# A GNN kernel on one core: eleven of 98 edge blocks of each maximum pass by one-hot products, with three adjacency tiles kept in DRAM meanwhile

## Chip, cores, metric

One core of a Trainium2 chip runs the whole program in one launch. The metric is the device time of that launch in microseconds, taken as the median over runs.

## What is computed

Four graph layers over 3125 nodes with 96 features and 50000 edges, sorted by destination: attention over edges, two "sage pool" layers, a weighted sum over edges, and 16 steps of propagation. The change is about the two pool layers. Each takes, for every node, the maximum over its incoming edges of rows of a pooled matrix:

```python
def _sage_pool_layer(x, src, dst, Wp, bp, Ws, Wn, b, n_nodes):
    m = jax.nn.relu(x @ Wp + bp)
    msgs = m[src]
    agg = jax.ops.segment_max(msgs, dst, num_segments=n_nodes)
    agg = jnp.where(jnp.isfinite(agg), agg, 0.0)
    return x @ Ws + agg @ Wn + b
```

Between the layers come a relu and an L2 norm of each row. The attention layer and the propagation use the graph as a dense matrix of edge counts, `adj`.

## The kernel before

Nodes are T = 25 tiles of P = 128 (NP = 3200); edges are NB = 98 blocks of BLK = 512. `adj` ([P, 25, 3200] f16) holds the edge counts, 160 KB of each partition, from its build to the end. The stages follow one another, each a block of five instruction streams that meet only at its end.

**Attention** (L1365) goes over 25 rows of 25 tiles, two tiles at a time. TensorE makes scores (L1438), ScalarE their exponentials, GpSimd clips them, TensorE transposes two tiles of `adj` (L1448), VectorE multiplies by them (L1537), TensorE sums the values (L1460). Six tiles are in flight. Once per row ScalarE copies the row's sums and TensorE turns them (`turn`, L1468). SyncE loads the next queries and stores rows.

**First layer** (`first_layer`) finishes the attention's residual, normalises, and makes the pooled rows (ScalarE's `pool_rows`, stored to `table` in DRAM) and the own rows (VectorE's `keep_own`), by GROUPS of 5, 5, 5, 5, 3 and 2 tiles. `second_layer` does the same work after the first pass: it gathers each node's maximum, and makes the next pooled rows.

**Edge-maximum pass** (`max_pass`), once after each of these. In steps m = 0 to 101 two jobs run beside each other:
- the maxima, four steps behind (block n = m - 4). GpSimd gathers the pooled rows of 512 edges by four indirect DMAs of 128 rows (L1613), into a ring of four buffers. TensorE transposes them (`turn_rows`, L1633). VectorE scans along the edges (L1716): the running maximum, multiplied by "same destination as the edge before" (0 or 1), which TensorE spreads over partitions from `same_all` (L1625) and ScalarE copies. TensorE transposes the result back (`turn_back`, L1672) into one of two banks, ScalarE copies it (`keep_rows`, L1792), SyncE stores it to `rows_dram`.
- the edge weights, one quarter of a tile per step: VectorE makes one-hots (`hots`, L1701 and L1703, nine operations, one step ahead), TensorE multiplies them (`lay_out`, L1643), ScalarE and VectorE keep a high and a low part (L1778, L1721), TensorE transposes pieces (L1653), ScalarE copies them (`keep_piece`, L1785), SyncE stores a tile every four steps.

The orders are written out by hand. TensorE's in one step is turn_rows, lay_out, spread_same, turn_piece, turn_back; VectorE's is scan, hots for the next step, low_part; ScalarE's is high_part, keep_same, keep_piece, keep_rows. The first pass also counts each node's edges: before every other `turn_back` from block 8 on, 25 products of one column each add up a tile of `adj` (L1664); from these sums VectorE finds each node's last edge (`find_ends`).

GpSimd's stream is this and no more:

```python
for n in range(NB):
    if n >= RING:
        pool.wait_ge(turned, n - RING + 1)
    for j in range(4):
        nc.gpsimd.indirect_dma_start(row[n % RING][:, j, :], None, table_dram,
                                     bass.IndirectOffsetOnAxis(ap=src_rows[:, 4 * n + j:4 * n + j + 1], axis=0)
                                     ).then_inc(gathered[n % RING], 16)
```

## Time and profile before

| | us |
|---|---|
| median of 3 runs | 2842.16 |
| lowest, highest | 2841.43, 2845.72 |
| the profiled execution's own time | 2850.47 |
| its span (first to last instruction) | 2848.7 |
| attention, 295 to 694 | 399 |
| first layer, 694 to 735 | 41 |
| first pass, 735.0 to 1243.3 | 508.3 |
| second layer, 1243.3 to 1305.8 | 62.5 |
| second pass, 1305.8 to 1815.5 | 509.7 |

PE is TensorE's matmuls and PEld its weight loads, DVE is VectorE, ACT ScalarE, POOL GpSimd, SP SyncE. A row of a group of instructions reads: line, engine, operation, output <- inputs, shapes, count | busy us in all, mean ns of one | idle us of the engine just before them and what ended that. A row in order of time reads: start, length, engine, line, operation, count of merged instructions, and in brackets the idle time before and its end. A row of a stretch reads: from:to, its length, then busy us with the count for PE, PEld, DVE, ACT and POOL, then TensorE's granted clock (1.00 is 2.4 GHz, 0.50 is 1.2 GHz), the DMA engines' mean busy share, and GB/s.

### The profile page before, as it was taken

Reading aid. Unit: us, or ns where it says so; the run is one execution under the profiler, and the core shown is the slowest. Engines: PE = TensorE matmul, PEld = TensorE weight load, DVE = VectorE, ACT = ScalarE, POOL = GpSimd, SP = SyncE. Lnnn points to the kernel's source line nnn. Section 1 sums busy time; section 2 is a strip of 40 time slices with the busy share of each in tenths; the row PEclk is TensorE's granted clock in tenths of the full one; section 3 lists DMA queues with packets and bytes.
Section 4 is the critical chain, followed back from the end, with each engine's and each line's share of the span. In section 5 each row is a group of like instructions: output and inputs, shape, how many; then the busy total and the mean of one; then the engine's idle time right before and its main releaser. Section 6 shows DMA issues by size and latency. Waiting matters only on the chain. (4 is left out here: it accounts for less than half of the span.)

```text
span 2848.7 us, 65295 instructions
## 1 busy us (share of the span) xinstructions
PE 2339.8 (82%) x25419; PEld 1799.3 (63%) x25419; DVE 1841.9 (65%) x5536; ACT 1217.1 (43%) x2920; POOL 1191.9 (42%) x1513
## 2 busy tenths in 40 slices
PE   6997899997777766667666666568799999999999
PEld 3222677775455544444444444358699999999998
DVE  6997799997777777747777777431344444444444
ACT  5997788886544444434444444321221111111110
POOL 2000799996577777754777777510000000000000
PEclk8999899998888888857887888569999999999999
DMA  5001100002444444453444444439300000000000
GB/s 181 1 1 31 34 13 11 13 12 57 115 122 120 120 125 113 125 109 79 123 119 119 120 120 122 113 130 333 117 2 2 2 2 2 2 2 2 2 2 18
DMA packets 236510, 201.85 MB, mean 71 GB/s; under 512 B 183975, under 2 KB 200418, under 8 KB 235912
## 3 DMA queue, kind: packets, MB, share of 16 engines
q1 hardware_dynamic: 205588, 154.10, 19.6%
q0 software_dynamic: 27072, 42.23, 6.0%
q8 instruction: 206, 3.38, 0.5%
q10 hardware_dynamic: 3540, 1.30, 0.2%
q14 instruction: 104, 0.85, 0.1%
HBM read 102.05 MB, written 97.85 MB: 70 GB/s over the span
## 5 line engine op out<-in xcount | busy, mean ns | idle before, releaser
L1613 POOL DMA_INDIRECT max_row<-table,max_src_rows x784 | 748.3, 954 | 308.7 <-issue 236.5
L2171 PE MATMUL prop<-g,adj 128*128 128x192 f16 x9216 | 770.2, 246 | 7.1 <-PEq L1842 7.1
L2171 PEld LDWEIGHTS prop<-g,adj 128*128 128x128 f16 x9216 | 759.1, 98 | 14.8 <-issue 12.4
L1523 POOL TENSOR_SCALAR e<-e 128x512 f32<-128x512 f32 (+1 forms) x625 | 366.6, 606 | 260.2 <-ACT e L1511 242.9
L1537 DVE TENSOR_TENSOR e<-e,a_ps 128x1024 f32<-128x1024 f32 (+1 forms) x313 | 371.8, 1195 | 51.4 <-PE a_ps L1448 29.9
L1716 DVE TENSOR_TENSOR_SCAN max_run<-max_same,max_run,max_col 96x512 f32<-96x512 f16 x196 | 249.7, 1274 | 233.6 <-issue 216.6
L1633 PE MATMUL max_col<-ident,max_row 128*96 128x128 f32 x784 | 151.5, 325 | 298.9 <-DMA max_row<-table,max_src_rows 298.8
L2260 ACT ACTIVATE g<-prop_state 128x96 f16<-128x96 f32 (+1 forms) x375 | 106.0, 283 | 634.6 <-DVE prop_state L2228 634.6
L1511 ACT ACTIVATE e<-s_ps 128x512 f32<-128x512 f32 (+1 forms) x625 | 335.6, 585 | 77.2 <-PE o_ps L1460 38.2
L1703 DVE TENSOR_SCALAR max_lane_w<-iota,max_tables 128x128 f16<-128x128 f16 x1200 | 325.0, 320 | 0.0
L2226 DVE SCALAR_TENSOR_TENSOR part<-prop,coef,prop_base 128x96 f32<-128x96 f32 x384 | 120.6, 314 | 312.2 <-PE prop L2171 225.8
L1643 PE MATMUL max_strip_ps<-max_key_hot,max_lane_w 128*128 128x400 f16 x1200 | 313.3, 407 | 5.3 <-DVE max_lane_w L1703 2.6
L1633 PEld LDWEIGHTS max_col<-ident,max_row 128*96 128x96 f32 x784 | 93.5, 146 | 332.5 <-DMA max_row<-table,max_src_rows 330.6
L1778 ACT ACTIVATE max_strip<-max_strip_ps 128x400 f16<-128x400 f32 x200 | 100.8, 504 | 446.3 <-PE max_strip_ps L1643 446.3
L1785 ACT ACTIVATE max_rows_w<-max_piece 128x896 f16<-128x896 f16 x200 | 166.9, 835 | 109.7 <-DMA weights<-max_rows_w 103.8
L1163 PE MATMUL count<-key_hot,lane_hot 128*128 128x400 f16 x600 | 195.0, 344 | 19.9 <-ACT lane_hot L1173 8.1
L1438 PE MATMUL s_ps<-q_tile,k_all 96*128 96x128 f16 (+1 forms) x2500 | 190.6, 220 | 21.1 <-DMA v_all<-v_dram 21.1
L1643 PEld LDWEIGHTS max_strip_ps<-max_key_hot,max_lane_w 128*128 128x128 f16 x1200 | 135.7, 115 | 110.1 <-issue 48.9
L1460 PE MATMUL o_ps<-e,v_all 128*25 128x128 f32 (+1 forms) x5000 | 197.5, 276 | 4.9 <-DVE e L1537 2.8
L1701 DVE TENSOR_SCALAR max_key_hot<-iota,max_tables 128x400 f16<-128x400 f16 x600 | 193.0, 322 | 3.6 <-PE max_strip_ps L1643 3.6
L2231 DVE TENSOR_TENSOR g<-prop_state,g 128x96 f16<-128x96 f32 (+1 forms) x375 | 96.9, 258 | 130.8 <-ACT g L2260 130.8
L1152 DVE TENSOR_SCALAR key_hot<-iota,tables 128x400 f16<-128x400 f16 x600 | 169.9, 308 | 7.9 <-PEq L713 7.9
(249 smaller groups left out, 2905.1 us busy)
## 6 DMA issues: line engine op xcount, KB each, us to landing
weights<-max_rows_w SPq DMA_DIRECT2D x100, 400.0 KB
rows_dram<-max_out SPq DMA_DIRECT2D x196, 192.0 KB
ws_w<-weights SPq DMA_DIRECT2D x50, 384.0 KB, 5.4
ws_w<-weights SPq DMA_DIRECT2D x50, 288.0 KB, 4.5
max_row<-table,max_src_rows POOLq DMA_INDIRECT x784, 2.5
ws_w<-weights SPq DMA_DIRECT2D x50, 128.0 KB, 2.8
k_all<-qk_dram SPq DMA_DIRECT2D x4, 600.0 KB
q_tile<-qk_dram SPq DMA_DIRECT2D x100, 24.0 KB
```

The source lines that it names most:

```text
L1163: mm = nc.tensor.matmul(count_ps[g % 2][:, 0:KEYS], lane_hot[:, g % RINGS, w, :], key_hot[:, g % RINGS, w, :], start=w == 0, stop=w == WIN ...
L1460: mm = nc.tensor.matmul(o_ps[row % 2][hd * VW:hd * VW + DH + 1, 0:w], v_all[:, t, hd, :], e_tile(u)[:, hd * w:(hd + 1) * w], start=t == 0, ...
L1511: nc.scalar.activation(e_tile(u), s_ps[u % S_RINGS][:, 0:HEADS * width(row)], ACT.Exp).then_inc(exped, 1)
L1523: nc.gpsimd.tensor_scalar(e_tile(u), e_tile(u), math.exp(10.0), math.exp(-10.0), ALU.min, ALU.max).then_inc(clipped, 1)
L1537: nc.vector.tensor_tensor(tile, tile, a.unsqueeze(2).to_broadcast([P, n, HEADS, w]), ALU.mult).then_inc(weighted, 1)
L1613: nc.gpsimd.indirect_dma_start(row[n % RING][:, j, :], None, table_dram, bass.IndirectOffsetOnAxis(ap=src_rows[:, 4 * n + j:4 * n + j + 1] ...
L1633: tr = nc.tensor.transpose(col_ps[n % 2][0:D, j * P:(j + 1) * P], row[n % RING][:, j, :], c.ident[:, :])
L1643: mm = nc.tensor.matmul(strip_ps[n % 2][:, 0:KEYS], lane_w[:, w, h, :], key_hot[:, w, :], start=w == 0 and h == 0, stop=w == WIN - 1 and h ...
L1701: nc.vector.tensor_scalar(key_hot[:, w, :], c.iota16[:, :], at(0), None, ALU.is_equal)
L1703: one_hot = nc.vector.tensor_scalar(lane_w[:, w, h, :], c.iota16[:, 0:P], at(1), at(2 + h), ALU.is_equal, ALU.mult)
L1716: nc.vector.tensor_tensor_scan(run[n % 2][:, :], same[n % SAME][:, :], col_ps[n % 2][0:D, :], run[1 - n % 2][:, BLK - 1:BLK], ALU.mult, AL ...
L2171: return nc.tensor.matmul(sums(step, t), adj[:, k, t * P:(t + 1) * P], states[:, k, :], start=start and t % 2 == 0, stop=k == END - 1 and ...
```

## The change

Eleven blocks of each pass, 7, 15, ... 87 (`FAR`), are no longer gathered. Their transposed rows come from TensorE: for each of the 25 node tiles VectorE compares the block's 512 source numbers (`ids`, spread over all partitions by DMA) with the numbers of the tile's 128 nodes, and two products, one with the high and one with the low f16 part of the pooled rows, add up in a bank of their own, `far_ps`. The scan reads that bank. The 25 tiles are spread over the steps between two such blocks (`far_tiles`), in six one-hot buffers. GpSimd gathers the other 87 blocks.

Room for the pooled parts, one-hots and ids is made in the last three tiles of `adj`: attention's start stores them to DRAM, the second pass loads them back from step 91 on. So edges are counted in attention instead, 25 one-column products before each row's turn, and the sums go through DRAM; `find_ends` runs at the first pass's step 0. Both layers keep the pooled rows also as high and low parts. The way back has one bank instead of two.

```diff
+def away(adj):
+    return adj[:, T - AWAY:T, :].rearrange("p k n -> p (k n)")
...
             load_q(1)
+            sp.dma_start(away_dram, away(adj)).then_inc(away_stored, 16)
...
+                for k in range(T):
+                    nc.tensor.matmul(o_ps[row % 2][:, deg_at(row)], adj[:, k, row * P:(row + 1) * P], c.ones16[:, :], start=k == 0, stop=k == T - 1)
                 nc.tensor.transpose(o_ps[row % 2][:, turned_at], o_sb[:, :], c.ident[:, :]).then_inc(o_turned, 1)
...
+            for b in range(2):
+                nc.scalar.activation(deg[:, b:T:2], o_ps[b][:, 400 + b:400 + T:2], ACT.Copy).then_inc(deg_kept, 1)
```

In the first layer (the second has the same two functions, and `pool_rows` waits in both for `lo_kept`):

```diff
                 if g >= 2:
                     act.wait_ge(stored[g % 2], 32 * (g // 2))
+                    act.wait_ge(lo_kept, g - 1)
...
+            def keep_high(g):
+                t, m = GROUPS[g]
+                act.wait_ge(pooled, t + m)
+                nc.scalar.activation(parts[:, t:t + m, 0, :], out[:, g % 2, 0:m, 0, :], ACT.Copy).then_inc(hi_kept, 1)
...
+            def keep_low(g):
+                t, m = GROUPS[g]
+                dve.wait_ge(hi_kept, g + 1)
+                nc.vector.tensor_tensor(parts[:, t:t + m, 1, :], out[:, g % 2, 0:m, 0, :], parts[:, t:t + m, 0, :], ALU.subtract).then_inc(lo_kept, 1)
```

In the pass:

```diff
+        def far_tiles(m):
+            for j, n in enumerate(FAR):
+                first, last = FAR[j - 1] + LEAD + 1 if j >= 1 else 1, n + LEAD - 1
+                if first <= m <= last:
+                    i, steps = m - first, last - first + 1
+                    return [(j, k) for k in range(T * i // steps, T * (i + 1) // steps)]
+            return []
...
-            for n in range(NB):
-                if n >= RING:
+            for i, n in enumerate(near):
+                if i >= RING:
-                    pool.wait_ge(turned, n - RING + 1)
+                    pool.wait_ge(turned, i - RING + 1)
...
+            def add_far(j, k):
+                if k == 0 and j >= 1:
+                    pe.wait_ge(scanned, FAR[j - 1] + 1)
+                pe.wait_ge(hot_made, T * j + k + 1)
+                for a in range(2):
+                    mm = nc.tensor.matmul(far_ps[0:D, :], parts[:, k, a, :], hot[(T * j + k) % HOTS], start=k == a == 0, stop=k == T - 1 and a == 1)
+                mm.then_inc(hot_used, 1)
...
             def turn_back(n):
                 pe.wait_ge(scanned, n + 1)
-                if n >= 2:
-                    pe.wait_ge(kept, n - 1)
+                if n >= 1:
+                    pe.wait_ge(kept, n)
...
+                for j, k in far_tiles(m):
+                    add_far(j, k)
...
+            def far_hot(j, k):
+                if k == 0:
+                    dve.wait_ge(ids_loaded[j % 2], 16 * (j // 2 + 1))
+                i = T * j + k
+                if i >= HOTS:
+                    dve.wait_ge(hot_used, i - HOTS + 1)
+                nc.vector.tensor_scalar(hot[i % HOTS], ids[j % 2], numbers[:, k:k + 1], None, ALU.is_equal).then_inc(hot_made, 1)
...
                 if m + 1 < PARTS:
                     hots(m + 1)
+                for j, k in far_tiles(m + 1):
+                    far_hot(j, k)
...
+                if n in FAR:
+                    j = FAR.index(n)
+                    if j + 2 < len(FAR):
+                        sp.wait_ge(hot_made, T * (j + 1))
+                        load_ids(j + 2)
+                    elif j == len(FAR) - 1 and away_dram is not None:
+                        sp.wait_ge(hot_used, T * len(FAR))
+                        sp.dma_start(away(adj), away_dram).then_inc(away_loaded, 16)
```

In the front GpSimd makes `ids` (source number less 1600, f16) and SyncE stores it.

TensorE in the first pass before the change, one step; L1643 is lay_out, L1625 spread_same, L1653 turn_piece, L1672 turn_back:

```order
L1633 MATMUL max_col<-ident,max_row 96x128 x4
L1643 MATMUL max_strip_ps<-max_key_hot,max_lane_w 128x400 x6
L1625 MATMUL max_same_ps<-max_same_all,ident 96x512
L1653 MATMUL max_piece<-ident,max_strip 128x128 x6
L1664 MATMUL max_back<-ones,adj 128x1 x25
L1672 MATMUL max_back<-ident,max_run 128x96 x4
```

And now, a step between two product blocks and behind it the step of a product block itself:

```order
L1734 MATMUL max_col<-ident,max_row 96x128 x4
L1753 MATMUL max_strip_ps<-max_key_hot,max_lane_w 128x400 x6
L1725 MATMUL max_same_ps<-max_same_all,ident 96x512
L1743 MATMUL max_far<-adj 96x512 x8
L1763 MATMUL max_piece<-ident,max_strip 128x128 x6
L1774 MATMUL max_back<-ident,max_run 128x96 x4
L1753 MATMUL max_strip_ps<-max_key_hot,max_lane_w 128x400 x6
L1725 MATMUL max_same_ps<-max_same_all,ident 96x512
L1763 MATMUL max_piece<-ident,max_strip 128x128 x6
L1774 MATMUL max_back<-ident,max_run 128x96 x4
```

Six or eight products (three or four tiles) stand between spread_same and turn_piece in seven steps of eight; the step of a product block has neither them nor transposes in; the degree products are gone.

VectorE in such a step now (L1829 is the scan, L1808 and L1810 are hots, L1865 the new comparison, L1834 low_part):

```order
L1829 SCALAR_TENSOR_TENSOR max_run<-max_same,max_run,max_col 96x512
L1808 TENSOR_SCALAR max_key_hot<-iota,max_tables 128x400
L1810 TENSOR_SCALAR max_lane_w<-iota,max_tables 128x128 x2
L1808 TENSOR_SCALAR max_key_hot<-iota,max_tables 128x400
L1810 TENSOR_SCALAR max_lane_w<-iota,max_tables 128x128 x2
L1808 TENSOR_SCALAR max_key_hot<-iota,max_tables 128x400
L1810 TENSOR_SCALAR max_lane_w<-iota,max_tables 128x128 x2
L1865 TENSOR_SCALAR adj<-adj,node_numbers 128x512 x4
L1834 TENSOR_TENSOR max_strip<-max_strip_ps,max_strip 128x25x16
```

Only the row of L1865 is new; it stands ahead of low_part.

TensorE in attention now, around a row's turn (L1539 values, L1527 transposes of adj, L1517 scores):

```order
L1539 MATMUL o_ps<-e,v_all 25x128 x8
L1527 MATMUL a_ps<-ident,adj 128x128 x2
L1549 MATMUL o_ps<-ones,adj 128x1 x25
L1550 MATMUL o_ps<-ident,o_sb 128x128
L1517 MATMUL s_ps<-q_tile,k_all 128x128 x8
```

The row of L1549 is new, once per row, between the transposes and the next scores.

## Rows read from the trace of the kernel before

**Rows 1.** Busy time of each engine by stage (busy us, count), clock, DMA
```profile
295.00:694.00 399.00, 393.43 (x8144) 290.89 (x8141) 371.76 (x313) 340.53 (x675) 366.72 (x626) 0.99 0.05 12
694.00:735.00 41.00, 19.07 (x75) 12.96 (x75) 22.66 (x112) 20.05 (x82) 0.81 (x2) 0.69 0.78 177
735.00:1243.30 508.30, 345.88 (x2736) 237.37 (x2736) 381.16 (x1110) 214.97 (x396) 373.57 (x392) 0.83 0.46 117
1243.30:1305.80 62.50, 46.70 (x150) 32.39 (x151) 28.26 (x152) 20.14 (x88) 23.69 (x25) 0.50 0.46 91
1305.80:1815.50 509.70, 334.09 (x2107) 222.74 (x2107) 379.31 (x1099) 214.77 (x396) 374.69 (x392) 0.81 0.45 117
```

**Rows 2.** The page's part 5, the gathers of both passes
```profile
L1613 POOL DMA_INDIRECT max_row<-table,max_src_rows x784 | 748.3, 954 | 308.7 <-issue 236.5
```

**Rows 3.** VectorE's scans in the first pass, as a group
```profile
L1716 DVE TENSOR_TENSOR_SCAN max_run<-max_same,max_run,max_col 96x512 f32<-96x512 f16 x98 | 124.8, 1274 | 115.1 <-issue 106.7 <-PE max_col L1633 8.2
```

**Rows 4.** VectorE in order of time, scans at the first pass's start (start, us)
```profile
749.16 1.26 DVE L1716 TENSOR_TENSOR_SCAN max_run<-max_same,max_run,max_col 96x512 f32<-96x512 f16 x1
...
752.89 1.27 DVE L1716 TENSOR_TENSOR_SCAN max_run<-max_same,max_run,max_col 96x512 f32<-96x512 f16 x1
...
756.64 1.26 DVE L1716 TENSOR_TENSOR_SCAN max_run<-max_same,max_run,max_col 96x512 f32<-96x512 f16 x1
```

**Rows 5.** TensorE in order of time, one step, and one tile's degree products
```profile
1006.96 0.77 PE L1664 MATMUL max_back<-ones,adj 128*128 128x1 f16 x25
...
1008.84 0.64 PE L1633 MATMUL max_col<-ident,max_row 128*96 128x128 f32 x4 [0.73 <-DMA max_row<-table,max_src_rows]
...
1009.32 1.18 PE L1643 MATMUL max_strip_ps<-max_key_hot,max_lane_w 128*128 128x400 f16 x6
...
1010.34 0.38 PE L1625 MATMUL max_same_ps<-max_same_all,ident 98*96 98x512 f16 x1
...
1010.91 0.55 PE L1672 MATMUL max_back<-ident,max_run 96*128 96x96 f32 x4
```

**Rows 6.** Stretches of 10 us of the first pass
```profile
745.00:755.00 10.00, 7.79 (x53) 4.19 (x54) 10.00 (x33) 4.58 (x9) 7.56 (x9) 1.00 0.24 59
755.00:765.00 10.00, 8.03 (x58) 4.32 (x56) 10.00 (x30) 5.32 (x11) 7.56 (x9) 1.00 0.40 100
...
1085.00:1095.00 10.00, 8.54 (x42) 5.84 (x40) 7.29 (x22) 4.53 (x8) 7.55 (x8) 0.50 0.51 133
```

**Rows 7.** VectorE in the adjacency stage, comparisons of 400 f16
```profile
152.37 0.54 DVE L1152 TENSOR_SCALAR key_hot<-iota,tables 128x400 f16<-128x400 f16 x2
...
153.00 0.31 DVE L1152 TENSOR_SCALAR key_hot<-iota,tables 128x400 f16<-128x400 f16 x1
```

**Rows 8.** VectorE, the scan before last of the first pass
```profile
1226.17 1.27 DVE L1716 TENSOR_TENSOR_SCAN max_run<-max_same,max_run,max_col 96x512 f32<-96x512 f16 x1 [3.43 <-PE max_col L1633]
```

**Rows 9.** Waits in the first pass (us, times, longest)
```profile
ACT max_rows_w L1785 <- DMA weights<-max_rows_w: 53.0, 24, 4.1
```

**Rows 10.** The start of attention: issue of loads, TensorE's first products
```profile
272.59 2.08 SPq L1414 DMA_DIRECT2D k_all<-qk_dram  x4
...
294.07 2.74 PE L1438 MATMUL s_ps<-q_tile,k_all 96*128 96x128 f16 x24 [21.08 <-DMA v_all<-v_dram]
```

**Rows 11.** Attention: two values, first and last query load of 23 rows, a wait
```profile
502.36 0.64 PE L1460 MATMUL o_ps<-e,v_all 128*25 128x128 f32 x16
...
503.60 0.64 PE L1460 MATMUL o_ps<-e,v_all 128*25 128x128 f32 x16
...
311.63 1.55 SPq L1407 DMA_DIRECT2D q_tile<-qk_dram  x4
...
663.41 2.72 SPq L1407 DMA_DIRECT2D q_tile<-qk_dram  x4
...
PEld o_ps L1460 <- DVE e L1537: 18.8, 86, 0.7
```

**Rows 12.** First layer, VectorE, one 480-wide operation
```profile
706.59 0.66 DVE L271 TENSOR_TENSOR l_x<-l_x,l_term 128x480 f32<-128x480 f32 x1
```

More of the change, by code:

```diff
@@ L62 @@
 W_SCALE = 1024.0
+MID = NP // 2
+AWAY = 3
+FAR = range(7, 88, 8)
+EVEN = NB // 16 * 16
 K_PROP = 16
@@ L252, in _ @@
                     pool_rows(s - 3)
+                if s >= 4 and group_of[s - 4] < group_of[s - 3]:
+                    keep_high(group_of[s - 4])
+            keep_high(len(GROUPS) - 1)
         @block.vector
@@ L301, in _, with second_layer @@
                     keep_own(g - 2)
-            for g in range(len(GROUPS) - 2, len(GROUPS)):
-                keep_own(g)
-def second_layer(nc, c, rows_dram, self_dram, Wn, Wp, bp, Ws, b, table, lists):
+                if g >= 3:
+                    keep_low(g - 3)
+            for g in range(len(GROUPS) - 3, len(GROUPS)):
+                if g >= len(GROUPS) - 2:
+                    keep_own(g)
+                keep_low(g)
+def second_layer(nc, c, rows_dram, self_dram, Wn, Wp, bp, Ws, b, table, parts, lists):
     RINGS = 4
@@ L433, in _ @@
                     pool_rows(s - MULTIPLY)
+                if s > MULTIPLY and group_of[s - 1 - MULTIPLY] < group_of[s - MULTIPLY]:
+                    keep_high(group_of[s - 1 - MULTIPLY])
                 if 0 <= s - TURN_O < T:
@@ L484, in _ @@
                     keep_own(s - 1 - MULTIPLY)
+                if s - 2 > MULTIPLY and group_of[s - 3 - MULTIPLY] < group_of[s - 2 - MULTIPLY]:
+                    keep_low(group_of[s - 3 - MULTIPLY])
                 if 0 <= s - 1 < T:
@@ L1388, in attention @@
         turned_at = slice(256, 256 + HEADS * VW)
+        deg_at = lambda row: slice(400 + row, 401 + row)
         sem = lambda name: ctx.enter_context(nc.semaphore(name))
@@ L1568, in max_pass @@
         col_ps = [ps(f"col{i}") for i in range(2)]
-        back_ps = [ps(f"back{i}") for i in range(2)]
+        back_ps, far_ps = ps("back"), ps("far")
         same_ps = ps("same_ps")
@@ L1657, in turn_back @@
                 pe.wait_ge(scanned, n + 1)
-                if n >= 2:
-                    pe.wait_ge(kept, n - 1)
-                if count and n in counted_before:
-                    t = counted_before[n]
-                    for k in range(T):
-                        nc.tensor.matmul(back_ps[0][:, 4 * D + t:4 * D + t + 1], adj[:, k, t * P:(t + 1) * P], c.ones16[:, :], start=k == 0, stop=k == T - 1)
-                if count and n == summed_before:
-                    pe.wait_ge(deg_kept, 1)
-                    nc.tensor.matmul(back_ps[0][:, cum_at], upper[:, :], c.deg[:, :], start=True, stop=True)
-                    nc.tensor.matmul(back_ps[0][:, total_at], c.ones[:, :], c.deg[:, :], start=True, stop=True)
-                if count and n == summed_before + 2:
-                    pe.wait_ge(cum_kept, 1)
+                if n >= 1:
+                    pe.wait_ge(kept, n)
+                elif upper is not None:
+                    pe.wait_ge(sums_read, 2)
                 for j in range(4):
-                    tr = nc.tensor.transpose(back_ps[n % 2][:, j * D:(j + 1) * D], run[n % 2][:, j * P:(j + 1) * P], c.ident[0:D, 0:D])
+                    tr = nc.tensor.transpose(back_ps[:, j * D:(j + 1) * D], run[n % 2][:, j * P:(j + 1) * P], c.ident[0:D, 0:D])
                 tr.then_inc(back, 1)
+            if upper is not None:
+                nc.tensor.matmul(back_ps[:, 0:T], upper[:, :], c.deg[:, :], start=True, stop=True).then_inc(ends_summed, 1)
+                nc.tensor.matmul(back_ps[:, T:2 * T], c.ones[:, :], c.deg[:, :], start=True, stop=True).then_inc(ends_summed, 1)
             for n in range(SAME - 1):
@@ L1707, in scan @@
                 dve.wait_ge(same_kept, n + 1)
-                dve.wait_ge(turned, n + 1)
+                if n in nth:
+                    dve.wait_ge(turned, nth[n] + 1)
+                    cols = col_ps[nth[n] % 2]
+                else:
+                    dve.wait_ge(hot_used, T * (FAR.index(n) + 1))
+                    cols = far_ps
                 if n >= 2:
@@ L1753, in _ @@
                     scan(m - LEAD)
[L1754 to L1757 removed]
                 if m + 1 < PARTS:
                     hots(m + 1)
+                for j, k in far_tiles(m + 1):
+                    far_hot(j, k)
+                if m == 0 and upper is not None:
+                    find_ends()
                 if m < PARTS:
```

131 lines of the change are left out of this document (86 added, 45 removed).

## The prediction

> **What bounds the kernel now.** I read the busy time by stage first [rows 1]. It tells the reader which stretches the change touches: attention (399 us), the first layer (41), the first edge-maximum pass (508.3), the second layer (62.5) and the second pass (509.7). What comes after the second pass, 1033 us, is not touched.
>
> In the passes no engine looks full in that view: PE is busy 68%, DVE 75%, POOL 73%. The group of the gathers tells more [rows 2]. POOL is busy 954 ns on each and idle 0.3 us before the next, and that idle time is "issue", work that the profile does not show. It waits for nobody in almost all of 784 cases. So a gather costs 1.25 us, a block of four 5.0 us, and 98 blocks 490 us: POOL's queue is the bound of a pass. Everybody else waits for it. Of DVE's scans, 98 wait 115 us [rows 3].
>
> How far behind POOL's pace do the others lie? At a pass's start DVE has to catch up, and there it is full [rows 4]: scans start 3.73 and 3.75 us apart, so a step costs DVE 3.74 us. PE's step at full clock is 2.62 us: the first transpose starts at 1008.84, the last one back ends at 1011.46 [rows 5]. DVE thus has 1.26 us of slack per step, PE 2.4 us at 2.4 GHz and none at 1.2 GHz. The granted clock alternates between these two levels: it is 1.00 while DVE is full, and drops to 0.50 in stretches in which PE waits for gathers [rows 6].
>
> **The change in the passes.** Eleven blocks per pass lose their 44 gathers. Between two of them lie seven gathered blocks, so one period is eight steps:
> - POOL: 7 x 4 x 1.25 = 35.0 us, before 40.0.
> - DVE gets 25 comparisons of 128x512 f16. The same instruction at 400 wide: two of them take 0.54 us, one 0.31 [rows 7], so each further one costs 0.23. For 512 I take 0.26; the bounds are 0.23 and 0.31, its full duration. Eight steps: 8 x 3.74 + 25 x 0.26 = 36.4 us.
> - PE gets 50 products of 512 columns and loses four transposes. The 512-column product L1625 starts at 1010.34, L1672 behind it (with six 128-wide transposes between) at 1010.91; by the six 400-wide ones, 1.02 us from start to start of what follows, a column costs 0.425 ns, 512 columns 0.215 us [rows 5]. Eight steps at full clock: 8 x 2.62 + 50 x 0.215 - 0.5 = 31.2 us.
>
> So **DVE takes over as the bound**, with POOL 1.4 us per eight steps behind it and PE 5 us if its clock is full. The order of waits allows this. The comparisons for a step are made one step ahead, six buffers hold more than the four tiles of a step, and PE reaches the transposes back (which now wait for ScalarE's copy of the block just before, since one bank is left) about when the scan ends. Only the fill of PE between turn_rows and turn_back grows, by up to 8 x 0.215 = 1.7 us, and it has 2.4.
>
> Sum for the first pass. Steps 0 to 3 took 14.2 us (735.0 to the first scan at 749.16); ten comparisons and their products fall in, PE is at 1.2 GHz there, and the end rows are found there too: 19. Steps 4 to 99: 96 x 3.74 = 359. The other 265 comparisons: 69. The tail: the scan before last starts at 1226.17 [rows 8], the stage ends at 1243.3, 17 us; one wait for a gather goes out of it, 16. Together 463 against 508.3.
>
> A stall stays: ScalarE waits 53 us per pass for the stores of the weights to leave the buffer, up to 4.1 us at a time [rows 9]. Now this lies under a 5.0 us step. With a step of 4.65 us and keep_rows behind it on ScalarE, part of it reaches PE and DVE: 0 to 16 us, I take 8. First pass: 471, **-37**.
>
> Second pass: the same, plus the reload of three adjacency tiles, 2.46 MB, issued at step 91. At the start of attention 3.8 MB (k_all 2.46, v_all 1.28, by their shapes) arrived within 21.5 us of the first issue [rows 10], so 14 us. The row store and weight stores issued next stand behind it, and an output buffer is waited for two steps (some 8 us) later: 0 to 8 us, I take 5. 463 + 8 + 5 = 476 against 509.7: **-34**. The bare degree products (25 times 0.77 us on PE [rows 5]) leave the first pass, where they lay in slack: 0.
>
> **What the change costs elsewhere.**
> - Attention gets those products, 0.77 us of PE per row. Here PE is the pace: values start 1.24 us apart [rows 11] while DVE, at 1.22 busy, overlaps its instructions. A row takes (663.41 - 311.63) / 22 = 15.99 us, against 12.5 pairs x 1.24 + 0.28 for the turn = 15.8. PE's floor becomes 16.55, +0.56 per row; nothing absorbed is +0.77; all of PE's 18.8 us of waits for DVE reused is about 0. I take 0.6 x 24 = 14, and 1.3 at the end (the last row's products with nothing beside them, and the copies and the store of the degrees). **+15**. The store of the three tiles is queued behind the loads of attention, beside a stage whose DMA share is 0.05: 0.
> - First layer: DVE gets a 480-wide subtraction per group; this form takes 0.66 us [rows 12]. ScalarE gets a copy alike. The two alternate, and a group's rows wait for the subtraction two groups back: 3 to 8 us, **+4**.
> - Second layer: its engines are less than half busy except PE at 0.50 clock [rows 1]; the copies fall in gaps, **+1**. In the front one operation and two stores join a queue that waits once at its end: **+1**.
>
> Sum: -37 - 34 + 15 + 4 + 1 + 1 = -50 by these terms. The profiled execution took 2850.47 us (span 2848.7), 8.3 above the median of the three runs, so it would be 2800 there and **2792 us** at the median.
>
> **One rule against the change.** The gathers did not grow longer where DVE was full of f16 comparisons: POOL is 7.56 of 10 us busy in such a stretch and in the others alike [rows 6]. The Trainium skill, page "SBUF — State Buffer", section "Who interferes with whom", says the opposite could happen: a VectorE instruction in a two-port mode, tensor_scalar among them, holds the port pair that GpSimd shares, and GpSimd then cannot write descriptors. By that rule the added comparisons would lengthen gathers; by the rows they don't, and the sum goes by the rows.
>
> **Rivals.**
> 1. *Looser coupling than the budgets.* Three engines within 15% of one another rarely keep the slowest one full. If DVE waits another 0.15 us in each of 192 steps, +29: 2821 us. For: DVE never before had so little room, and a single bank for the way back ties ScalarE in. Against: at 745 to 765 us DVE was full with the same chain.
> 2. *Better than budgeted.* Attention absorbs most of the products (15 becomes 5) and the stores stall nobody (13 less): 2769 us.
> 3. *Slower: PE's clock.* PE's 31.2 us per period hold at 2.4 GHz only. At a mean granted clock c the period is 31.2 / c: at 0.86 PE passes DVE. The two passes have 24.5 periods, so the 50 us of the sum are gone at a period of 36.4 + 50 / 24.5 = 38.4, which is a clock of 0.81. If the clock stays as now, 0.81 to 0.83 in the passes [rows 1], the time is between 2821 and 2843; at 0.72 the period is 43.3 and the time 2961. It decides from 0.81 down. For: the clock is below that today in many stretches, and PE gets more to do. Against: it was 1.00 when PE was 78% busy in small gaps [rows 6], and PE is to be over 85% busy now.
> 4. *Slower: gathers blocked.* If each comparison held back a gather by its 0.31 us, POOL's 436 us per pass would be 436 + 275 x 0.31 = 521, with the ends 539, and the time 2842 + 31 + 29 + 21 = 2923. Against it speak [rows 6]. The rule above makes this one possible.
> 5. *No change in effect*: a hidden order between products and gathers keeps 5 us per step, a time within a few us of before. Nothing in the order shows it.
>
> **How the numbers follow.** Forecast 0.54 (own range 2775 to 2812), rival 1 0.18, rival 2 0.12, rival 3 0.08 (most of it from 2836 up), rival 4 0.04, rival 5 0.04. A measurement of this kernel can tell about 0.2%, 6 us, from no change. Faster: 0.54 + 0.18 + 0.12 + 0.03 = 0.87; same: 0.04; slower: 0.09. The range leaves out rivals 3 to 5 above and the best part of rival 2: 2758 to 2832.
>
> **What would show it.** Right: passes of some 470 and 480 us; POOL idle before gathers "until PE max_col" instead of issue alone; DVE over 90% busy with comparisons of about 0.26 us each; granted clock over 0.9; attention 14 us longer. Wrong: gathers of over 1 us (rival 4); DVE waiting for far or max_col products at a clock of 0.8 (rival 3); scans waiting with PE's clock full (rival 1). I am wrong outright if a pass stays above 490 us.

## The result

Against the kernel before, on the same chip, the change is **slower by 0.73%**: 2866.07 us median (2860.67 to 2870.74, 8 runs) beside 2845.98 (2841.43 to 2847.89, 8 runs), ratio 1.0073, 95% interval 1.0061 to 1.0085. The forecast was 2792, range 2758 to 2832. It missed in sign as well as in size.

The profiled execution took 2862.59 us (span 2860.9), 12.1 more than that of before. Its stages, in the columns of [rows 1]:

```profile
288.70:704.70 416.00, 408.76 (x8775) 307.42 (x8775) 371.88 (x313) 341.94 (x677) 365.97 (x627) 0.99 0.06 16
704.70:744.90 40.20, 20.90 (x75) 15.06 (x75) 25.70 (x118) 23.45 (x88) 1.12 (x4) 0.63 0.83 180
744.90:1254.60 509.70, 407.94 (x2617) 256.02 (x2617) 446.58 (x1384) 216.81 (x396) 387.83 (x348) 0.92 0.46 115
1254.60:1318.00 63.40, 46.48 (x150) 32.35 (x150) 30.78 (x158) 22.41 (x94) 23.96 (x25) 0.50 0.48 90
1318.00:1829.70 511.70, 409.65 (x2613) 256.02 (x2613) 444.96 (x1374) 216.57 (x396) 389.30 (x348) 0.91 0.47 120
```

Cut at the first instruction of each stage, in both traces:

| us | before | after | forecast, difference | measured, difference |
|---|---|---|---|---|
| attention, from the first scores | 401.8 | 416.0 | +15 | +14.2 |
| first layer | 39.2 | 40.3 | +4 | +1.1 |
| first pass | 508.2 | 509.6 | -37 | +1.4 |
| second layer | 62.5 | 63.5 | +1 | +1.0 |
| second pass | 509.6 | 511.6 | -34 | +2.0 |
| ahead of attention | 294.1 | 288.7 | +1 | -5.4 |
| behind the second pass | 1033.3 | 1031.2 | 0 | -2.1 |

The last two rows move by such amounts between profiled executions: in the kernels below that leave the start of attention alone it begins between 289.0 and 293.9 us, and what follows the second pass takes 1031.7 to 1036.4. The other rows leave no doubt. The cost came as forecast, and the gain of the passes did not come at all: each pass issues 348 gathers instead of 392 and is not a microsecond shorter.

The gathers show why. This is their group, of both passes, and it answers to [rows 2]:

```profile
L1713 POOL DMA_INDIRECT max_row<-table,max_src_rows x696 | 777.1, 1117 | 283.6 <-issue 250.5 <-POOLq L94 32.2 <-PE max_col L1734 0.9
```

Their number fell by 11% and their mean rose from 954 to 1117 ns, 17%. The idle time before each is the same 0.3 us of "issue". POOL waited for TensorE to free its buffers 0.9 us in all, so it is still the bound: 348 x (1.117 + 0.305) = 495 us per pass, and before it was 392 x (0.954 + 0.305) = 494. TensorE's transposes still wait for gathers (who waited, us, times):

```profile
PE max_col L1734: 146.2, 79
```

VectorE's comparisons cost it what the forecast said, 0.263 us from start to start, and yet it is not the bound. Its scans of gathered blocks and its comparisons in the first pass:

```profile
L1829 DVE TENSOR_TENSOR_SCAN max_run<-max_same,max_run,max_col 96x512 f32<-96x512 f16 x87 | 110.3, 1267 | 49.2 <-issue 39.5 <-PE max_col L1734 9.4
...
L1865 DVE TENSOR_SCALAR adj<-adj,node_numbers 128x512 f16<-128x512 f16 x275 | 78.2, 337 | 0.0
```

The scans wait 49 us, less than the 115 of [rows 3] but far from nothing. The next rows set POOL and VectorE side by side, in order of time:

```profile
1079.10 1.54 POOL L1713 DMA_INDIRECT max_row<-table,max_src_rows  x1 [0.30 <-issue]
1080.94 0.94 POOL L1713 DMA_INDIRECT max_row<-table,max_src_rows  x1 [0.30 <-issue]
1082.18 1.02 POOL L1713 DMA_INDIRECT max_row<-table,max_src_rows  x1 [0.30 <-issue]
1083.51 1.89 POOL L1713 DMA_INDIRECT max_row<-table,max_src_rows  x1 [0.30 <-issue]
1085.70 0.94 POOL L1713 DMA_INDIRECT max_row<-table,max_src_rows  x1 [0.30 <-issue]
...
1079.58 0.86 DVE L1865 TENSOR_SCALAR adj<-adj,node_numbers 128x512 f16<-128x512 f16 x3
1080.37 0.55 DVE L1834 TENSOR_TENSOR max_strip<-max_strip_ps,max_strip 128x400 f16<-128x400 f32 x1
1080.85 1.26 DVE L1829 TENSOR_TENSOR_SCAN max_run<-max_same,max_run,max_col 96x512 f32<-96x512 f16 x1
...
1083.38 0.30 DVE L1808 TENSOR_SCALAR max_key_hot<-iota,max_tables 128x400 f16<-128x400 f16 x1
1083.62 0.52 DVE L1810 TENSOR_SCALAR max_lane_w<-iota,max_tables 128x128 f16<-128x128 f16 x2
1084.06 1.12 DVE L1865 TENSOR_SCALAR adj<-adj,node_numbers 128x512 f16<-128x512 f16 x4
```

Three comparisons run from 1079.58 to 1080.44, and the gather that lies over them takes 1.54 us and ends at 1080.64. Four run from 1084.06 to 1085.18, and the gather over them takes 1.89 us and ends at 1085.40: each ends 0.2 us behind the last comparison. The gather of 1080.94 lies wholly over the scan and takes 0.94, the one of 1082.18 over hots and takes 1.02. Counted over both passes by what they overlap, the 509 gathers that meet no comparison average 967 ns with 5 above 1.2 us, and the 187 that meet one average 1525 ns with 156 above 1.2 us. Of these 156, 75 end 0.12 to 0.26 us behind the last comparison of the run, and 79 end 0.81 to 0.95 us behind it: a gather is held, as it looks, at one of two places, shortly before its end or shortly after its start. The longest takes 2.33 us:

```profile
L1713 POOL DMA_INDIRECT max_row<-table,max_src_rows x696: 940/947/2325, 745.9 to 1812.8; - x174
```

(In this row the three numbers are the shortest, the median and the longest, in ns.)

### The profile page after: what moved, and what is told of

Same layout as the page of the kernel before. It is cut to its first block and busy times, and to the rows that moved or that the text cites. A ratio compares the mean times of both kernels' runs of the same rounds, so it can differ in the third digit from the quotient of the medians.

```text
span 2860.9 us, 67858 instructions
## 1 busy us (share of the span) xinstructions
PE 2486.5 (87%) x26431; PEld 1865.3 (65%) x26431; DVE 1978.8 (69%) x6097; ACT 1227.0 (43%) x2934; POOL 1222.3 (43%) x1428
## 5 line engine op out<-in xcount | busy, mean ns | idle before, releaser
L1713 POOL DMA_INDIRECT max_row<-table,max_src_rows x696 | 777.1, 1117 | 283.6 <-issue 250.5
L1810 DVE TENSOR_SCALAR max_lane_w<-iota,max_tables 128x128 f16<-128x128 f16 x1200 | 321.5, 316 | 0.0
L1753 PE MATMUL max_strip_ps<-max_key_hot,max_lane_w 128*128 128x400 f16 x1200 | 285.4, 366 | 13.2 <-DVE max_lane_w L1810 10.3
L1829 DVE TENSOR_TENSOR_SCAN max_run<-max_same,max_run,max_col 96x512 f32<-96x512 f16 x174 | 220.5, 1267 | 102.3 <-issue 79.0
L1743 PE MATMUL max_far<-adj 128*96 128x512 f16 x1100 | 279.7, 396 | 0.0
L1734 PE MATMUL max_col<-ident,max_row 128*96 128x128 f32 x696 | 116.4, 293 | 146.4 <-DMA max_row<-table,max_src_rows 146.2
L1743 PEld LDWEIGHTS max_far<-adj 128*96 128x96 f16 x1100 | 144.4, 131 | 110.0 <-issue 20.0
L1517 PE MATMUL s_ps<-q_tile,k_all 96*128 96x128 f16 (+1 forms) x2500 | 190.1, 219 | 20.7 <-DMA v_all<-v_dram 20.7
L1539 PE MATMUL o_ps<-e,v_all 128*25 128x128 f32 (+1 forms) x5000 | 196.8, 275 | 4.1 <-DVE e L1621 2.1
L1753 PEld LDWEIGHTS max_strip_ps<-max_key_hot,max_lane_w 128*128 128x128 f16 x1200 | 115.7, 105 | 117.9 <-DVE max_lane_w L1810 55.0
L1808 DVE TENSOR_SCALAR max_key_hot<-iota,max_tables 128x400 f16<-128x400 f16 x600 | 185.3, 309 | 4.5 <-PE max_strip_ps L1753 4.5
```

The source lines that it names most:

```text
L1517: mm = nc.tensor.matmul(s_ps[u % S_RINGS][:, hd * w:(hd + 1) * w], k_st[:, hd, t * P:(t + 1) * P], q_st[:, row % 2, hd, 0:w], start=True, ...
L1539: mm = nc.tensor.matmul(o_ps[row % 2][hd * VW:hd * VW + DH + 1, 0:w], v_all[:, t, hd, :], e_tile(u)[:, hd * w:(hd + 1) * w], start=t == 0, ...
L1713: nc.gpsimd.indirect_dma_start(row[i % RING][:, j, :], None, table_dram, bass.IndirectOffsetOnAxis(ap=src_rows[:, 4 * n + j:4 * n + j + 1] ...
L1743: mm = nc.tensor.matmul(far_ps[0:D, :], parts[:, k, a, :], hot[(T * j + k) % HOTS], start=k == a == 0, stop=k == T - 1 and a == 1)
L1753: mm = nc.tensor.matmul(strip_ps[n % 2][:, 0:KEYS], lane_w[:, w, h, :], key_hot[:, w, :], start=w == 0 and h == 0, stop=w == WIN - 1 and h ...
L1810: one_hot = nc.vector.tensor_scalar(lane_w[:, w, h, :], c.iota16[:, 0:P], at(1), at(2 + h), ALU.is_equal, ALU.mult)
```

## The experiments

Theory A: comparisons on VectorE keep POOL from finishing a gather, above all in a row. Theory B: TensorE's products, or the store, loads and buffers around them, do it. One number serves throughout: what a comparison costs the gathers, (mean gather - 0.951) x 696 / 550 us, where 0.951 is the mean with the comparisons left out, 696 the gathers and 550 the comparisons of both passes. In the change it is 0.166 x 1.265 = **0.21 us**.

**1. Without comparisons.** It leaves out every comparison after the first six; the products read those six again and again, and the loads of `ids` go by the scans instead.

```
-                    dve.wait_ge(hot_used, i - HOTS + 1)
+                    return
-                pe.wait_ge(hot_made, T * j + k + 1)
+                pe.wait_ge(hot_made, min(T * j + k + 1, HOTS))
...
-                        sp.wait_ge(hot_made, T * (j + 1))
+                        sp.wait_ge(scanned, n + 1)
```

> Left out: after the first six one-hots no comparison is made, and the products read those six over and over. Products, skipped gathers, order and waits for the products stay. Theory A (back-to-back comparisons in a two-port mode hold POOL's writing of gathers back): the mean gather falls from 1.117 us back to 0.95 to 0.97, POOL needs 348 x 1.25 = 435 us per pass, and a pass takes 455 to 470 us instead of 510, the total 2770 to 2790 us. Theory B (the gathers are lengthened by TensorE's products, by their traffic, or by the fewer buffers in time, not by VectorE): gathers stay above 1.08 us and a pass above 500, total above 2850.

Measured: 2757.80 us, ratio to before 0.9678 (0.9656 to 0.9700). Passes 452.8 and 454.3.

```profile
L1713 POOL DMA_INDIRECT max_row<-table,max_src_rows x696 | 661.9, 951 | 284.4 <-issue 248.1 <-POOLq L94 32.0 <-PE max_col L1734 4.3
```

The gathers are back at 951 ns with every product in place. Theory B is out. The total is 12 below the range of A, since the passes came out at POOL's own 348 x 1.256 = 437 and 16 to 17 us for the ends. With 348 gathers a pass that is the floor. The run takes 0.26 us of VectorE's time away with each comparison too, so it can't tell the form of the comparison from the mere work; experiments 3 to 7 do.

**2. Without products.** All but a block's first are one column wide:

```
-                    mm = nc.tensor.matmul(far_ps[0:D, :], parts[:, k, a, :], hot[(T * j + k) % HOTS], start=k == a == 0, stop=k == T - 1 and a == 1)
+                    cols = slice(0, BLK if k == a == 0 else 1)
+                    mm = nc.tensor.matmul(far_ps[0:D, cols], parts[:, k, a, :], hot[(T * j + k) % HOTS][:, cols], start=k == a == 0, stop=k == T - 1 and a == 1, skip_group_check=True)
```

> Left out: each product of a one-hot but a block's first is one column wide instead of 512, so TensorE has some 10 us per eight steps less to do. Comparisons stay. Theory A: gathers stay at 1.10 to 1.14 us, a pass at 505 to 512, total 2855 to 2870. Theory B (TensorE's products are what slows the passes): gathers fall below 1.0 us, passes to 455 to 470, total 2770 to 2790.

Measured: 2868.80 us, ratio 1.0073 (1.0049 to 1.0098), passes 507.7 and 512.8.

```profile
L1713 POOL DMA_INDIRECT max_row<-table,max_src_rows x696 | 775.9, 1115 | 283.3 <-issue 249.1 <-POOLq L94 32.0 <-PE max_col L1734 2.1
```

Taking the work off TensorE changes nothing, as A says; 0.21 us per comparison again.

**3. Comparisons put apart.** One between the two lane operations of each window, the fourth behind the subtraction:

```
+                tiles = far_tiles(n) if n >= 1 else []
...
                     for h in range(2):
                         one_hot = nc.vector.tensor_scalar(lane_w[:, w, h, :], c.iota16[:, 0:P], at(1), at(2 + h), ALU.is_equal, ALU.mult)
+                        if h == 0 and w < len(tiles):
+                            far_hot(*tiles[w])
...
-                for j, k in far_tiles(m + 1):
-                    far_hot(j, k)
                 if m < PARTS:
                     low_part(m)
+                for j, k in far_tiles(m + 1)[WIN:]:
+                    far_hot(j, k)
```

> The same comparisons, but never two side by side on VectorE: one between the two lane operations of each of the three windows, the fourth behind the subtraction that makes the low part. Theory A in its form that only a run of comparisons back to back keeps POOL out (a single one of 0.34 us is caught up with in between): gathers that meet a comparison fall from 1.53 us to 1.0 or less, the mean to 0.96 to 1.0, a pass to 465 to 485 us, total 2805 to 2830. Theory A2 (each comparison costs a gather its 0.2 to 0.3 us wherever it stands): mean gather still 1.08 to 1.15, total within 10 us of 2866.

Measured: 2806.92 us, ratio **0.9851** (0.9833 to 0.9869), passes 478.8 and 480.1.

```profile
L1713 POOL DMA_INDIRECT max_row<-table,max_src_rows x696 | 714.4, 1026 | 283.5 <-issue 249.0 <-POOLq L94 32.1 <-PE max_col L1734 2.4
```

The same instructions and waits in another order are worth 59 us against the change: the price of a comparison falls from 0.21 to 0.095. It does not fall to nothing. The gathers that meet one average 1053 ns, 56 of them above 1.2 us.

**4. Two inputs.** The comparison as a tensor_tensor:

```
-nc.vector.tensor_scalar(hot[i % HOTS], ids[j % 2], numbers[:, k:k + 1], None, ALU.is_equal)
+nc.vector.tensor_tensor(hot[i % HOTS], ids[j % 2], numbers[:, k:k + 1].to_broadcast([P, BLK]), ALU.is_equal)
```

> Each comparison as a tensor_tensor with the node number broadcast from a stride-0 operand, so two inputs are read from SBUF. Theory A (it is the mode of the one-input comparison that keeps POOL out): gathers back to 0.95 to 1.0 us, but each comparison takes 0.55 to 0.6 us instead of 0.26, VectorE's period is 8 x 3.74 + 25 x 0.57 = 44 us, and it is the bound: a pass of 520 to 560, total 2880 to 2960. Rival (any VectorE access over that long keeps POOL out): gathers as long or longer than now, over 1.15 us.

Measured: 3066.92 us, ratio 1.0764 (1.0739 to 1.0788), passes 612.8 and 611.8. The group of the gathers, and a gather with the run that it meets:

```profile
L1713 POOL DMA_INDIRECT max_row<-table,max_src_rows x696 | 977.4, 1404 | 283.3 <-issue 250.6 <-POOLq L94 32.1 <-PE max_col L1734 0.6
...
1005.75 2.96 POOL L1713 DMA_INDIRECT max_row<-table,max_src_rows  x1 [0.30 <-PE max_col L1734]
...
1006.01 1.88 DVE L1865 TENSOR_TENSOR adj<-adj,node_numbers 128x512 f16<-128x512 f16 x3
```

A miss, and the useful one: I had meant this form to leave POOL alone. It is 0.60 us from start to start and holds gathers worse, 0.57 us per comparison, and POOL is the bound at 348 x 1.709 = 595 a pass. In that trace three run from 1006.01 to 1007.89 and the gather of 1005.75 ends at 1008.71, 0.8 us later still. In all 160 gathers above 1.2 us that meet a run, the end lies 0.81 to 0.91 us behind the run's last comparison; none is held shortly before its end. So it is not only the fast form with one input that does it. The Trainium skill, page "SBUF — State Buffer", section "Who interferes with whom", says that a VectorE instruction with two SBUF inputs contends with GpSimd instructions that read SBUF, and infers that writing descriptors isn't touched. The trace agrees with the first part as far as it goes: a gather here takes its 128 row numbers from `src_rows` in SBUF, and 0.57 us per comparison is lost. The second part is neither shown nor refuted, since the trace doesn't name what a gather does at the place where it is held.

**5. The form with an accumulator.** Back to back as in the change:

```
-nc.vector.tensor_scalar(hot[i % HOTS], ids[j % 2], numbers[:, k:k + 1], None, ALU.is_equal)
+nc.vector.tensor_scalar(hot[i % HOTS], ids[j % 2], numbers[:, k:k + 1], None, ALU.is_equal, ALU.add,
+                        accum_out=found[:, i:i + 1])
```

> The comparisons back to back as in the change, but in the form that also sums up its result into a column, which runs at one element a cycle: about 0.6 us each instead of 0.26. Theory A (the fast form with one input in SBUF keeps POOL out; also two inputs do, as the run with two inputs showed): gathers at 0.95 to 0.98 us, VectorE the bound at 8 x 3.74 + 25 x 0.6 = 45 us per eight steps, a pass of 545 to 575 us, total 2935 to 2995. Rival (any long VectorE work over SBUF keeps POOL out): gathers over 1.3 us, POOL the bound at 595 us a pass as with two inputs, total above 3030.

Measured: 2999.60 us, ratio 1.0534 (1.0509 to 1.0559), passes 574.3 and 575.5.

```profile
L1714 POOL DMA_INDIRECT max_row<-table,max_src_rows x696 | 681.2, 979 | 495.6 <-PE max_col L1735 255.1 <-issue 207.4 <-POOLq L94 33.2
...
L1866 DVE TENSOR_SCALAR_CACHE_REDUCE adj<-adj,node_numbers 128x512 f16<-128x512 f16 x550 | 387.9, 803 | 0.0
```

As long an instruction as with two inputs (0.67 us from start to start, hence 5 us above the range), yet it costs the gathers 0.035 us. POOL now waits 255 us for buffers: VectorE is the bound. So the length of an instruction alone is not the cause either. The same section of the Trainium skill excepts exactly this form of tensor_scalar from the two-port modes that shut GpSimd out; the trace agrees, with gathers of 979 ns.

**6 and 7. Quarters and halves.** Each comparison in four of 128 columns, or two of 256, back to back:

```
+                for q in range(4):
+                    cols = slice(q * P, (q + 1) * P)
+                    one_hot = nc.vector.tensor_scalar(hot[i % HOTS][:, cols], ids[j % 2][:, cols], numbers[:, k:k + 1], None, ALU.is_equal)
```

> Each comparison cut into four of 128 columns, back to back, the width of the lane operations that never lengthened a gather. Theory B1 (long instructions in a row leave POOL no gap, short ones do): gathers at 0.95 to 1.02 us, VectorE the bound at 8 x 3.74 + 25 x 4 x 0.21 = 51 us per eight steps, a pass near 630, total near 3100. Theory B2 (any run of instructions in the fast form keeps POOL out for its whole length, here 3.4 us): gathers meet runs of up to 16 and average over 1.3 us.

> Each comparison in two halves of 256 columns, back to back as in the change. In four quarters an instruction came every 0.164 us and cost gathers 0.013 us each. Theory A (what counts is how much of an instruction's time the data holds the port; short ones leave POOL its gap): gathers at 1.00 to 1.04 us, VectorE the bound with halves every 0.2 us, 8 x 3.74 + 50 x 0.2 = 40 us per eight steps, a pass near 505, total 2850 to 2870. Rival (only the quarters are short enough, halves keep POOL out for the whole run of 1.6 us): gathers above 1.15 us, a pass above 520, total above 2890.

Measured: quarters 2990.66 us, ratio 1.0503 (1.0477 to 1.0528), passes 572.1 and 571.8; halves 2868.27 us, ratio 1.0068 (1.0049 to 1.0087), passes 511.6 and 510.8. First the quarters:

```profile
L1713 POOL DMA_INDIRECT max_row<-table,max_src_rows x696 | 686.7, 987 | 481.4 <-PE max_col L1734 241.6 <-issue 207.6 <-POOLq L94 32.3
...
L1867 DVE TENSOR_SCALAR adj<-adj,node_numbers 128x128 f16<-128x128 f16 x2200 | 377.7, 296 | 0.0
```

Then the halves:

```profile
L1713 POOL DMA_INDIRECT max_row<-table,max_src_rows x696 | 671.9, 965 | 376.2 <-issue 227.0 <-PE max_col L1734 117.1 <-POOLq L94 32.1
...
L1867 DVE TENSOR_SCALAR adj<-adj,node_numbers 128x256 f16<-128x256 f16 x1100 | 252.4, 335 | 0.0
```

The same form on the same data, in runs of up to sixteen, costs the gathers 0.046 and 0.018 us per comparison, and no gather is above 1.2 us. The rival of a hold over the whole run is out, and in such runs the limit lies between 256 and 512 columns. But VectorE pays: quarters come every 0.164 us (I had taken 0.21, hence the 110 us below the forecast), 0.66 per comparison, and halves every 0.22 on the mean, 0.44, instead of 0.26. What POOL gains VectorE loses, and the halves end where the change did, with the bound on the other engine.

**8. Pairs.** Two ahead of the subtraction, two behind:

```
-                for j, k in far_tiles(m + 1):
+                for j, k in far_tiles(m + 1)[0:2]:
                     far_hot(j, k)
...
                     low_part(m)
+                for j, k in far_tiles(m + 1)[2:4]:
+                    far_hot(j, k)
```

> The change's order, with a step's comparisons in two runs of at most two, ahead of and behind the subtraction that makes the low part. In the change's trace a run of two lengthened the gathers it met by 0.30 us together, a run of three by 0.57, one of four by 0.82; alone among short ones 0.14 each, alone between long other work 0.07. Theory A (the price is by the length of a run): excess 80 x 0.61 + 70 x 0.38 + 10 x 0.30 = 78 us over both passes and some 12 as ever, a mean gather of 1.07 us, a pass 15 us shorter than the change's, total 2830 to 2842. Rival (the price is by the number of comparisons): total 2860 to 2870.

Measured: 2812.71 us, ratio 0.9875 (0.9858 to 0.9893), passes 482.1 and 486.6.

```profile
L1713 POOL DMA_INDIRECT max_row<-table,max_src_rows x696 | 720.2, 1035 | 282.5 <-issue 246.4 <-POOLq L94 31.0 <-PE max_col L1734 5.2
```

Better than either expectation: 0.106 us per comparison, half of that in the change and about that of single ones among the hots (0.095). The rival, a price by number, is out. By place, the 159 pairs between the hots and the subtraction lengthened the gathers that they met by 0.30 us a pair at most, as I had read from the change; the 80 pairs behind the subtraction by 0.16 at most. So the place of a run counts beside its length, and I had priced both places alike.

**9. Degrees first.** Experiment 3 with the 625 degree products made at attention's start:

```
+            for row in range(T):
+                for k in range(T):
+                    nc.tensor.matmul(o_ps[row % 2][:, deg_at(row)], adj[:, k, row * P:(row + 1) * P], c.ones16[:, :], start=k == 0, stop=k == T - 1)
             pe.wait_ge(kv_loaded, 80)
...
-                for k in range(T):
-                    nc.tensor.matmul(o_ps[row % 2][:, deg_at(row)], adj[:, k, row * P:(row + 1) * P], c.ones16[:, :], start=k == 0, stop=k == T - 1)
```

> The spread comparisons of the run before, and the 625 degree products made at once at attention's start, where TensorE waits some 21 us for the values to land, instead of 25 per row. Theory (the products cost attention their time because TensorE is its pace): attention goes back from 417 to 402 to 406 us, total 2792 to 2799. Rival (attention is longer for another reason, such as the store of the three tiles): attention stays at 416, total 2807 or up to 15 more, if the products don't fit in the wait at the start.

Measured: 2800.12 us (2796.32 to 2805.68), ratio 0.9836 (0.9817 to 0.9854). Attention from its first scores 402.1, in experiment 3 416.6: the products were its whole growth. The total fell by about half of that, for the wait at the start did not hold them all. TensorE in order of time:

```profile
293.53 3.55 PE L1555 MATMUL o_ps<-ones,adj 128*128 128x1 f16 x128 [2.92 <-issue]
297.26 1.71 PE L1555 MATMUL o_ps<-ones,adj 128*128 128x1 f16 x59 [0.18 <-issue]
298.83 1.44 PE L1517 MATMUL s_ps<-q_tile,k_all 96*128 96x128 f16 x12
```

The products themselves go at 0.028 us each, 17 us for 625, but pauses of 3 to 6 us lie between groups of 128, in which TensorE waited for nothing that the profile shows. The first scores start at 298.8 instead of 293.0.

**10. Between long ones.** Experiment 9 with a step's comparisons behind the scan, amid the hots, ahead of the subtraction and behind it:

```
+                        if n >= 1 and h == 0 and w == 1:
+                            for j, k in far_tiles(n)[1:2]:
+                                far_hot(j, k)
...
                     scan(m - LEAD)
+                for j, k in far_tiles(m + 1)[0:1]:
+                    far_hot(j, k)
...
                     hots(m + 1)
+                for j, k in far_tiles(m + 1)[2:3]:
+                    far_hot(j, k)
...
                     low_part(m)
+                for j, k in far_tiles(m + 1)[3:4]:
+                    far_hot(j, k)
```

> As the run with the degrees first, but of a step's comparisons one stands behind the scan, one in the middle of the nine hots, one between the hots and the subtraction, the fourth behind the subtraction, so that at most one lies among the short one-input comparisons. Theory A: a gather's excess falls further, mean 0.97 to 1.00 instead of 1.03 us, a pass another 10 to 18 us shorter, total 2770 to 2785. Rival (VectorE, not POOL, is the pace by now, or each comparison costs the same wherever it stands): the same as the run with the degrees first within 5 us.

Measured: **2785.41 us** (2780.47 to 2792.00), ratio **0.9784** (0.9764 to 0.9803): the fastest kernel of the study that computes all of it, 2.2% below before. Gathers and passes (the latter in the columns of [rows 1]):

```profile
L1714 POOL DMA_INDIRECT max_row<-table,max_src_rows x696 | 698.0, 1003 | 284.0 <-issue 248.5 <-POOLq L94 32.2 <-PE max_col L1735 3.4
...
L1833 DVE TENSOR_TENSOR_SCAN max_run<-max_same,max_run,max_col 96x512 f32<-96x512 f16 x174 | 220.3, 1266 | 28.4 <-PE max_col L1735 22.6 <-issue 5.8
...
741.50:1212.50 471.00, 399.80 (x2617) 233.54 (x2617) 445.64 (x1384) 214.91 (x396) 349.33 (x348) 0.96 0.51 125
1275.80:1746.70 470.90, 396.07 (x2613) 232.33 (x2613) 443.88 (x1374) 215.23 (x396) 348.68 (x348) 0.96 0.52 130
```

0.066 us per comparison. By place, and counted as what the gathers that meet a comparison take above 944 ns, which bounds the price from above: 0.14 us amid the hots, 0.06 behind the scan or behind the subtraction, 0.02 between the hots and the subtraction. The scans of both passes wait 28 us where in the change they wait 102. The passes are 8 to 9 us shorter than in experiment 9, a little under the 10 to 18 expected, and the total ends at the edge of the range.

All of them in one table. Where VectorE is the bound POOL waits for buffers, so its gathers could have come to lie beside the comparisons instead of over them. They did not: 312 gathers meet a half and average 983 ns, 398 meet a quarter and average 1015, 453 meet one of the accumulator form and average 992, where in the change 187 meet a comparison and average 1525. Where POOL is the bound, a pass is 348 x (mean gather + 0.305) and 13 to 20 us for the ends, in experiment 10 too:

| kernel | gather, ns | us a comparison costs the gathers | passes, us | who is the bound |
|---|---|---|---|---|
| without comparisons | 951 | 0 | 452.8, 454.3 | POOL |
| halves in a row | 965 | 0.018 | 511.6, 510.8 | VectorE |
| accumulator form in a row | 979 | 0.035 | 574.3, 575.5 | VectorE |
| quarters in a row | 987 | 0.046 | 572.1, 571.8 | VectorE |
| single, at four places, at most one amid the hots | 1003 | 0.066 | 471.1, 470.9 | POOL, VectorE close |
| single, among the hots | 1026 | 0.095 | 478.8, 480.1 | POOL |
| pairs | 1035 | 0.106 | 482.1, 486.6 | POOL |
| three or four in a row (the change) | 1117 | 0.21 | 509.6, 511.6 | POOL |
| two inputs, in a row | 1404 | 0.57 | 612.8, 611.8 | POOL |

## Why the prediction was wrong

**The step that failed** is POOL's line of the sum, 7 x 4 x 1.25 = 35.0 us per eight steps, and behind it the sentence "by the rows they don't, and the sum goes by the rows". The measured line is 28 x (1.117 + 0.305) = 39.8 us, against 40.0 before: the longer gathers ate all that the fewer ones had freed. [Rows 6] were right and did not bear on the question. VectorE was full there of a scan, a subtraction, 128-wide lane operations and 400-wide hots that stand singly between narrow ones; nowhere in a pass did two wide one-input comparisons stand side by side. The change added the first runs of them. A busy share said nothing of it, the order of the instructions would have. With no row of the kind, the cost had to be bounded: nothing at one end, and at the other a gather that waits for the whole run, 4 x 0.26 us, which is what happened to the worst of them (2.33 us is even 1.38 above the median).

**Rival 4** was the case, and it had a chance of 0.04. Its formula holds with another price: 436 + 275 x 0.21 = 494, with its own 18 us for the ends 512, measured 509.6 and 511.6. I had put each comparison at its full 0.31 us, so that its total, 2923, was 57 too high as its chance was too low. The rule that I set against the rows names a mechanism that fits in part (two inputs and narrow pieces, experiments 4, 6 and 7, show where it doesn't suffice), and I gave it up for rows that did not test it.

**VectorE's budget** was right, though the change never got to it. The forecast had 463 us for a pass with 0.26 us per comparison. Where VectorE is the bound the same sum can be read off: quarters, 463 + 275 x (0.66 - 0.26) = 573, measured 572; the accumulator form, 463 + 275 x (0.67 - 0.26) = 576, measured 575; halves, 463 + 275 x (0.44 - 0.26) = 512, measured 511. It also speaks against rival 1, as no 0.15 us per step were lost in these three, though POOL and TensorE had more room there than forecast. In experiment 10 the passes took 471.1 and 470.9, where I had said 471 and 476, but that match is luck: POOL is the bound there, with 348 x (1.003 + 0.305) = 455 and 16 for the ends.

**The stalls** were over-sized as far as the runs show. I took 5 us for the reload in the second pass. It is 1.4 us longer than the first in the kernel before, which has no reload, 2.0 in the change, and from 1.0 shorter to 1.5 longer in eight of the experiments; 5.1 and 4.5 in experiments 2 and 8 are not explained. I took 8 us for ScalarE's waits for the weight stores; in experiments 1 and 10, at 4.5 and 4.6 us a step, the passes came out at POOL's own pace and the same 16 us for the ends, so these waits cost nothing there.

**TensorE's clock** (rival 3) went the way of the forecast: 0.92 and 0.91 in the passes, from 0.83 and 0.81. Experiment 2, whose products are one column wide and whose time is that of the change, says besides that TensorE's added work set nothing.

**Attention** was right in size (+14.2 against +15) and in cause: without the products it is back at 402.1. **The first layer** was over-sized, +1.1 against +4, below my bound of 3: VectorE has 3 us more to do there, but its waits for ScalarE's pooled rows fell from 3.6 to 0.6 us, against 1.6 us of new waits for ScalarE's copies. **The second layer** was right, +1.0. **Rivals 1, 2 and 5** did not come about. The passes look like rival 5, but no hidden order did that: experiment 3 has every wait and every instruction of the change and its passes are 31 us shorter.

**What stays open.** Why a 512-wide comparison holds POOL up and a 256-wide one hardly does, even in a row, is not shown. The pace of the three widths in a row, 0.164, 0.196 (the median) and 0.263 us, fits 0.131 us for each instruction and 0.26 ns for each column; by this estimate the part that grows with the columns is a fifth, a third and half of the time. A reading that fits is that POOL gets in during the rest, and no run tests it. Nor is it shown what a gather does at the two places where it is held. That the two-input form holds it at the early one alone, and the fast form at both, is a start for whoever wants to know.

## What to carry to other kernels

When GpSimd issues gathers and sets the pace, look at what VectorE runs beside it as a sequence, not as a busy share: here 512-wide one-input f16 comparisons in a row, and above all comparisons with two inputs in SBUF, lengthened the gathers. Put no two such operations side by side; here that alone turned +0.7% into -1.5%, and with better places and the degree products moved, -2.2%. The price of a single one went from 0.14 us amid the hots to 0.02 between them and the subtraction, so its place has to be tried. And a row in which a mechanism doesn't show is evidence against it only if it holds the same form, width and neighbours as what the change adds; otherwise the mechanism needs a price from both sides and a real chance.

## What was not expected of the hardware

- Order is worth as much as work: 550 comparisons of 0.26 us cost the gathers 0.21 us each in runs of three and four, 0.106 in pairs, 0.066 spread over four places of a step.
- Comparisons with two inputs from SBUF cost the gathers 0.57 us each, more than twice the fast form; the accumulator form, even longer (0.67 us against 0.60 from start to start), costs 0.035.
- Halving a comparison's width in the same run takes the price from 0.21 to 0.018 us.
- The hold goes both ways. 323 of the 2200 quarters took over 0.40 us where the median is 0.257, and every one of them ends within 0.03 us of the end of a gather; only one of the 324 gathers that end amid a run of quarters does so without such a long quarter.
- A held gather ends either 0.12 to 0.26 or 0.81 to 0.95 us after the last comparison of the run.
